# Two-layer transformer kernel: the last batch's layer-0 feed-forward steps, placed a key chunk earlier among layer 1's head groups

**Profile.** One profiled execution on the slowest core, in us unless ns is written; L12 is line 12 of the kernel. 1 busy time (PEld: TensorE's weight loads), 2 busy tenths in 40 slices (PEclk: granted clock), 3 DMA queues, 4 the chain that ended last, 5 costly groups with the idle time before them and its releaser, 6 DMA issues.

```text
span 578.1 us, 8816 instructions; the slowest of 8 cores (574.7 to 578.1 us)
## 1 busy us (share of the span) xinstructions
PE 548.5 (95%) x3202; PEld 349.0 (60%) x3202; DVE 384.2 (66%) x688; ACT 333.5 (58%) x506; POOL 270.6 (47%) x223
## 2 busy tenths in 40 slices
PE   8899999999999999899988999999999998999997
PEld 7545556545654565344455445457667787888886
DVE  5668766887578557858676765894743356856456
ACT  3456655656476546545646556767466556665653
POOL 3167563757274546455222012505343455566664
PEclk9999999999999999899999899999999999999999
DMA  7038052002000000000000000000000000000000
GB/s 166 21 81 249 2 133 104 1 1 74 1 2 1 0 1 1 1 1 1 2 1 0 2 1 0 2 1 0 1 1 2 1 1 1 0 19 2 0 1 24
DMA packets 11472, 13.03 MB, mean 23 GB/s; under 512 B 1408, under 2 KB 8992, under 8 KB 11424
## 3 DMA queue, kind: packets, MB, share of 16 engines
q1 hardware_dynamic: 11424, 12.41, 8.1%
HBM read 11.86 MB, written 0.55 MB: 21 GB/s over the span
## 4 chain that ended last, share of the span: by engine, by line
PE 65%; DVE 18%; ACT 7%; issue 7%; POOL 3%; DMA 1%; SPq 0%; POOLq 0%; ACTq 0%; DVEq 0%
PE ring L1448 37%; PE O L1448 15%; PE Y L1448 10%; DVE nm L1283 3%; DVE nm L1156 3%; PE Y L1562 1%; DVE st L1118 1%; DVE th L1359 1%; ACT th L1038 1%; POOL hs L860 1%; ACT nrm L908 1%; POOL rstd L791 1%; DVE acc L1418 1%; DVE qk L1150 1%; PE ring L1738 1%
## 5 line engine op out<-in xcount | busy, mean ns | idle before, releaser
L860 POOL TENSOR_TENSOR hs<-hs,th 128x512 f32<-128x512 f32 x63 | 93.2, 1481 | 96.2 <-DVE th L1359 96.2
L1448 PE MATMUL O<-Pt,V 128*64 128x512 f32 (+1 forms) x512 | 99.1, 613 | 0.0
L937 ACT ACTIVATE Pt<-ring 128x1024 f32<-128x1024 f32 x64 | 65.4, 1022 | 56.2 <-PE ring L1448 54.7
L1359 DVE SCALAR_TENSOR_TENSOR th<-th,ring 128x512 f32<-128x512 f32 x64 | 43.9, 687 | 74.9 <-ACT th L1038 74.5
L1448 PE MATMUL ring<-hT,w 128*128 128x512 f32 (+1 forms) x336 | 92.3, 410 | 0.7 <-ACT V L919 0.5
L1156 DVE TENSOR_REDUCE nm<-ring 128x2 f32<-128x1024 f32 x64 | 75.9, 1222 | 21.2 <-PE ring L1448 21.1
L805 POOL TENSOR_TENSOR PS<-PS,Pt 128x1024 f32<-128x1024 f32 x32 | 77.0, 2406 | 26.8 <-ACT Pt L937 24.6
L1448 PE MATMUL ring<-qk 64*128 64x512 f32 x512 | 83.7, 425 | 5.9 <-DVE nm L1156 4.0
L1000 ACT ACTIVATE Pt<-ring 128x1024 f32<-128x1024 f32 x64 | 65.1, 1023 | 41.2 <-PE ring L1448 41.0
L1283 DVE TENSOR_REDUCE nm<-ring 128x2 f32<-128x1024 f32 x64 | 76.1, 1221 | 18.5 <-PE ring L1448 18.1
L1035 ACT ACTIVATE hs<-ring 128x512 f32<-128x512 f32 x63 | 37.5, 596 | 62.8 <-PE ring L1448 62.7
(11 more groups left out here) (208 smaller groups left out, 755.5 us busy)
## 6 DMA issues: line engine op xcount, KB each, us to landing
wgu<-wgu SPq DMA_DIRECT2D x8, 512.0 KB, 8.3
wd<-wd SPq DMA_DIRECT2D x8, 256.0 KB, 8.9
biasd<-tabx SPq DMA_DIRECT2D x1, 2048.0 KB, 12.6
xin<-x SPq DMA_DIRECT2D x4, 256.0 KB, 3.3
Pt<-wqkv SPq DMA_DIRECT2D x3, 256.0 KB, 5.8
out<-acc SPq DMA_DIRECT2D x4, 128.0 KB, 2.0
Pt<-wmod SPq DMA_DIRECT2D x2, 128.0 KB, 5.2
Pt<-wmod SPq DMA_DIRECT2D x1, 256.0 KB, 7.2
```

What stands on the lines that cost most here:

```text
L860: pool.tensor_tensor(hs[:, turn(ph, n), :], hs[:, turn(ph, n), :], th[:, n % 2, :], ALU.mult).then_inc(hs_up.sem, 1)
L937: act.activation(Pt[:, jc, :, :], unit(ph, "sc0", p, jc)[:, :, :], EXP, scale=SCALE0).then_inc(p0_up.sem, 1)
L1359: dve.scalar_tensor_tensor(th[:, n % 2, :], th[:, n % 2, :], 1.0, unit(ph, "gu", n)[:, 0, :], ALU.add, ALU.mult).then_inc(gs_up.sem, 1)
L1448: return pe.matmul(o, lhsT, rhs, start=start, stop=stop, **k)
```

**Timings so far.**

| | before |
|---|---|
| time, median of 3 runs | 580.31 us |
| profiled execution, its own time | 579.82 us |
| span of the slowest core in it | 578.1 us |
| TensorE matmul busy | 548.5 us (95%) |
| VectorE busy | 384.2 us (66%) |
| ScalarE busy | 333.5 us (58%) |
| GpSimd busy | 270.6 us (47%) |
| chain that ended last | PE 65%, DVE 18%, ACT 7%, issue 7% |

**Task.**

```python
x = x + ga * _L0_attn_ref(h, ...)            # ends in: out @ Wout + bout
h = _layernorm(x, axis=-1) * (1 + cb) + sb
...
logits = hs @ w_gate
probs = jax.nn.softmax(logits, axis=1)
best = jnp.argmax(probs, axis=1)
mask = jax.nn.one_hot(best, E, dtype=jnp.int32)
locations = jnp.cumsum(mask, axis=0) - 1
mask = mask * (locations < C).astype(jnp.int32)
...
x = x + gb * _L0_ffn_ref(h, ...)
# layer 1, per batch
h = _layernorm(x, axis=-1) * (1 + ca) + sa
attn = jax.nn.softmax(jnp.einsum('bhsd,bhtd->bhst', q, k) * scale, axis=-1)
```

**Modification.** In the first group `zt` and `rzb` come a chunk earlier, beside `z0`, and `rz0` a chunk earlier; `out0` and `ln 1` move from the second group's first chunk to the first group's last. In the second group each following piece (`lnb 1`, `ht 1`, `gate0`) moves a chunk earlier, and `pos` moves from the third group's first chunk (before its second score product) to the second group's last chunk. The steps themselves, their operands and their count stay as they are.

```diff
--- before.py
+++ after.py
@@ -196,17 +196,16 @@
                         add(nxt[0], "max1", nxt[1], m)
                 if jc and not hp:
                     add(k, "pv1", g, jc - 1)
-                if n == 2 and not hp:
-                    after0(last, (2, jc))
                 if hp == 1:
                     if n == 0 and jc == 1:
-                        add(last, "z0", PAIRS - 1)
-                    if n == 0 and jc > 1:
-                        add(last, ("zt", "rz0")[jc - 2], PAIRS - 1)
+                        for s in ("z0", "zt", "rzb"):
+                            add(last, s, PAIRS - 1)
                     if n == 0 and jc == 2:
-                        add(last, "rzb", PAIRS - 1)
+                        add(last, "rz0", PAIRS - 1)
+                    if n == 0 and jc == 3:
+                        after0(last, (1, 0))
                     if n == 1:
-                        after0(last, (1, jc))
+                        after0(last, (1, jc + 1) if jc < 3 else (2, 0))
                     if n == 2:
                         before1(last, (2, jc))
                     if prev and jc == 1:
```

**Forecast.** The prediction took TensorE, busy 95% of the span, to bound the kernel. Added waits of 2.3 us less removed waits of 3.3 us gave -1.0 us, from 580.3 to 579.3 us, range 577.2 to 582.0 us.

**Effect.** New time over old: 0.9975, so close to no change.

| | before | after |
|---|---|---|
| time, median of 13 runs each | 579.21 us | 577.90 us |
| ratio of the times | | 0.9975, 95% interval 0.9967 to 0.9983 |
| profiled execution, its own time | 579.82 us | 577.28 us |
| span of the slowest core in it | 578.1 us | 575.5 us |
| spans of all eight cores | 574.7 to 578.1 us | 573.0 to 575.5 us |

The change makes the kernel faster by 0.25% (0.17 to 0.33%), which is 1.4 us of 579.2 (1.0 to 1.9).

A forecast was written before the change was run, and what follows sets the result against it.

The forecast's parts named there:

- the stall at the start of the third head group: Third group: position product's 0.7 us wait for bank Y and next maxima's 1.4 us behind the residual update should both go.
- The removed waits: TensorE stalls in the second and third head groups that should go: 1.2, 0.7 and 1.4 us, 3.3 us in all.
- The 1.2 us wait in the second group: Second group: TensorE's 1.2 us wait for maxima behind layer 0's residual and statistics on VectorE should go.
- The added waits: New TensorE waits from the moved output projection, expert choice and position product: 0.9, 1.0 and 0.4 us, sum 2.3 us.
- For Y behind the output projection: Transposed maxima right after the output projection wait for VectorE to read Y: 0.7 us plus 0.2 us signal, 0.9 us.
- For the position product ahead of the transposed maxima: Position product now before the transposed maxima: adds some 0.4 us.
- for the expert choice between two maxima: Expert choice, 2.3 us of VectorE holding a ring buffer, now between maximum 6 and maximum 7: 1.0 us put on TensorE.
- The sum: Whole kernel: 2.3 us added less 3.3 us removed, net -1.0 us, from 580.3 to 579.3 us.
- The step that it missed: Opening step: TensorE bounds the kernel, so step order is worth only the stalls made or removed on it; matmuls stay the same.
- The way to the other side: Expert choice and output chain delay maximum 7 and the projection's read by their whole length: adds 5.2 us, 585.5 us.

The follow-up runs named there:

- second half alone: Kernel before with only the expert choice moved to the second group's third chunk and the position product to its fourth, first group unchanged; ratio to before 0.9983.

**Why the prediction was right, and what it missed.**

The prediction was 579.3 us, within 2%, as 580.3 less 1.0 us; measured were 577.9 us and a gain of 1.4 us (1.0 to 1.9). It had the direction, and the size within the interval. Of the 1.4 us by which its 579.3 is too high, 1.1 us is the starting value: 580.3 was the median of three runs, and 13 runs gave 579.2.

- **The main cause of the gain** is the stall at the start of the third head group. Before, the position product waited there for Y, the PSUM bank that it shares with other steps (0.7 us), and VectorE had the positions' steps and layer 0's residual update queued ahead of the row maximum that frees TensorE's buffer (1.4 us); this much was predicted. With the position product and its VectorE work a group earlier, behind an expert choice that is also earlier, the third group went from 21.63 to 19.57 us, and the fall of TensorE's clock behind the stall went too, which was not predicted. With only the first group changed and the third as before, both waits and the clock falls stayed, and the kernel took 0.9995 times the old time (0.9986 to 1.0005). With the first group as before and the expert choice and position product moved, the third group took 19.60 us, no core fell, and the ratio was 0.9983 (0.9974 to 0.9992).
- **The removed waits were over-sized.** The forecast was that 3.3 us of waits go: 1.2 us for maxima in the second group, and the 0.7 and 1.4 us in the third. The 0.7 us went. The maxima went on costing TensorE 0.4 us in both places, even with nothing of layer 0 ahead of them. TensorE's idle time in the third group fell by 1.5 us (3.34 to 1.82) where 2.1 was forecast; the rest of that group's 2.06 us is mostly the position product's own work, which only moved to the second group. That 2.06 comes near the forecast 2.1 is luck.
- **The 1.2 us wait in the second group** was to go with the output projection in the first group. It shrank to 0.4, and a wait of 0.4 us for maxima beside it went, but the same move brought 0.8 us for bank Y, 0.6 us behind ScalarE's exponentials and 0.2 us for GpSimd's masked keys. Made alone, this move was worth 0.01 us at equal clock over the changed part, the first three head groups. The prediction had left exponentials and keys out.
- **The added waits.** For Y behind the output projection 0.9 us was put, 0.8 measured: VectorE's reading is 0.69 of it, and the 0.2 us put for the signal is shown by no run (TensorE started 0.06 us after the reading ended). A wait of 0.4 us for the maxima had stood in that place before, so only 0.4 was new. For the position product ahead of the transposed maxima 0.4 was put, and 0.4 measured; for the expert choice between two maxima 1.0, and 0.5 measured. That term was mis-sized: while VectorE worked through the choice, TensorE had two products and a weighted sum to run that needed neither it nor its buffer.
- **The sum** owes its closeness to misses that cancel. In the changed part, on cores at full clock, TensorE's idle time fell by 0.7 us where 1.0 was forecast: 1.0 us more in the first group, 0.2 less in the second, 1.5 less in the third. Another 0.3 us came off its busy time for the same products, which no term had and no run explains; so the part is 1.06 us shorter.
- **The step that it missed** is the first: that the order of steps is "worth only the stalls that it makes or removes on TensorE". TensorE's clock falls behind some stalls, too. Before, six of eight cores ran a few us of the changed part at half clock, five of them in the third group after TensorE had been busy only 4.71 of 7 us (on core 0), one in the second behind the 1.2 us wait. They needed 66.04 to 66.71 us for the part instead of 65.52; after, no core fell there. Averaged over the eight cores the part went from 66.10 to 64.50 us, 1.6 us, of which 0.6 is this. Over 27 executions before and 12 after, the mean span of a core fell by 1.8 us (576.4 to 574.6) and the mean clock rose from 0.9943 to 0.9969; between cores at equal mean clock the difference is only 0.8 to 0.9 us. So about half of the gain is the clock. The clock row of the page before showed the fall, and the sum had no term for it.
- **The way to the other side**, that the moved chains cost their whole length (585.5 us), did not come. But a kernel with only the position product moved, right behind the expert choice, did become slower, by 1.6 us (1.0 to 2.1): TensorE waited 1.9 us for the choice and then ran at half clock.

**What to carry to other kernels.**

When side work is moved among the steps of a TensorE-bound stage, look at the queue of the engine that frees TensorE's buffers: the work costs what it delays there. A wait need not go whole: here 0.4 us of a wait of 1.4 us stayed. Move a consumer together with its producer, as a consumer moved alone turned a gain of 2.0 us in one group into a loss of 1.6 us in all. Split a group's change into TensorE's idle and busy time, since work that only moved to the neighbour is no gain. And count each stall of TensorE twice where it may lower the clock: read the granted clock of every core after it, not only the wait.

**What the runs showed of the hardware that was not expected.**

- The clock fell to 1.2 GHz behind stalls that look small: before, at the third group's start, the longest wait was 1.4 us, and TensorE was busy 4.71 of the 7 us ahead of the fall (core 0). Core 4 fell in the second group, behind a wait of 1.2 us and 2 us in which TensorE was busy for 0.82. Where the longest wait was 1.9 us, the clock fell on all eight cores.
- The 1.2 us wait brought a fall on only 2 of the 24 cores in the profiles of the three kernels that have it (the kernel before, the one with the second half alone, the one with only the position product moved).
- The same instructions don't always bring the fall. Core 5 before shows the same thin stretch and no fall behind it:

```profile
310.00:317.00 7.00, 4.71 (x38) 2.48 (x30) 5.55 (x21) 3.15 (x5) 3.03 (x5) 1.00 0.01 2
317.00:324.00 7.00, 6.39 (x33) 3.11 (x30) 6.51 (x10) 3.89 (x7) 1.22 (x2) 1.00 0.00 1
```

- In 27 executions of the kernel before, the cores' mean clocks lie mostly at four values, and with each step down the mean span is 1.0 to 1.1 us longer: 574.4 us at 1.000, 575.5 at 0.997, 576.6 at 0.994, 577.6 at 0.991.
- So cores with the same program differ by the falls they meet: before, core 5 had a mean clock of 1.000 and a span of 574.9 us, core 0 had 0.991 and 578.1. The metric takes the slowest core, so a removed fall helps it where that core had it.
